# Loading expert weights in halves of 128 KB behind neighbouring heads of an attention kernel

### What is the reference?

```python
# cross attention, b = 4, n = 128, h = 16, d = 64; context of 2048 rows
sim = jnp.einsum('bhid,bhjd->bhij', q * scale, k)
attn = jax.nn.softmax(sim, axis=-1)
out = jnp.einsum('bhij,bhjd->bhid', attn, v)
...
# experts: w1 is (8, 128, 512), w2 is (8, 512, 128), float32
g = x_attn.reshape(MICRO_BATCHES, E, tpe, Dx)
h = jax.nn.gelu(jnp.einsum('metd,edf->metf', g, w1) + b1[None, :, None, :], approximate=False)
y = jnp.einsum('metf,efd->metd', h, w2) + b2[None, :, None, :]
out = jax.nn.gelu(y @ next_w + next_b, approximate=False)
```

### Which lines change?

Each load is split in two DMAs of 128 KB. The first half is asked for behind the transpositions of the head in `LOADS`, where the whole load was; the second half behind those of the next head. The count that ScalarE waits for doubles, so it still waits for the whole block.

```diff
-            def load_weights(n):
+            def load_weights(n, part):
...
-                dst = raw_of(k)[:, 512 * half:512 * half + 512]
+                dst = raw_of(k)[:, 512 * half + 256 * part:512 * half + 256 * part + 256]
                 if k < 4:
-                    sp.dma_start(dst, w1[n]).then_inc(S(f"w_in{k % 4}"), 16)
+                    sp.dma_start(dst, w1[n, :, 256 * part:256 * part + 256]).then_inc(S(f"w_in{k % 4}"), 16)
                 else:
-                    sp.dma_start(dst.rearrange("p (t n) -> p t n", t=FT),
-                                 w2[n - E].rearrange("(t p) n -> p t n", p=P)).then_inc(S(f"w_in{k % 4}"), 16)
+                    sp.dma_start(dst.rearrange("p (t n) -> p t n", t=FT // 2),
+                                 w2[n - E].rearrange("(t p) n -> p t n", p=P)[:, FT // 2 * part:FT // 2 * (part + 1)]).then_inc(
+                                     S(f"w_in{k % 4}"), 16)
 
             LOADS = (1, 3, 5, 7, 24, 26, 28, 30, 37, 39, 41, 43, 45, 47, 49, 51)
...
                 if i in LOADS:
-                    load_weights(LOADS.index(i))
+                    load_weights(LOADS.index(i), 0)
+                elif i - 1 in LOADS:
+                    load_weights(LOADS.index(i - 1), 1)
...
             def weight_scale(k):
 
-                act.wait_ge(S(f"w_in{k % 4}"), 32 * (k // 4 + 1))
+                act.wait_ge(S(f"w_in{k % 4}"), 64 * (k // 4 + 1))
...
             def weight_hi(k):
 
-                act.wait_ge(S(f"w_in{k % 4}"), 32 * (k // 4 + 1))
+                act.wait_ge(S(f"w_in{k % 4}"), 64 * (k // 4 + 1))
```

### What does the profiler show before the change?

The page is one execution under the profiler, slowest core; times in us unless marked ns, Lnnn a source line. Parts: engine busy times, 40 slices in busy tenths (PEclk is TensorE's granted clock), DMA queues, the critical chain, the costliest instruction groups (busy, mean ns, idle before and its releaser), DMA issues.

```text
span 446.1 us, 10363 instructions
## 1 busy us (share of the span) xinstructions
PE 428.9 (96%) x3951; PEld 310.2 (70%) x3951; DVE 393.4 (88%) x945; ACT 339.8 (76%) x440; POOL 327.9 (74%) x209
## 2 busy tenths in 40 slices
PE   4999999999999999999999999999999999998996
PEld 3875567567777776777777776767767667777765
DVE  5668899989999999999899799998799989998775
ACT  1487765898688798987888998879887796787463
POOL 1147659767777897877889988769998999888410
PEclk9999999999999999999999999999999999999999
DMA  8906999999999999999999999999999999997000
GB/s 268 384 16 124 176 198 176 177 167 166 180 170 200 199 154 183 211 206 205 203 189 215 179 197 206 214 207 196 200 209 197 204 179 202 204 189 116 4 2 25
DMA packets 274705, 79.12 MB, mean 177 GB/s; under 512 B 265359, under 2 KB 272352, under 8 KB 274272
## 3 DMA queue, kind: packets, MB, share of 16 engines
q1 hardware_dynamic: 272656, 76.36, 94.1%
q10 hardware_dynamic: 2000, 2.10, 1.5%
HBM read 11.60 MB, written 0.26 MB: 27 GB/s over the span
## 4 chain that ended last, share of the span: by engine, by line
PE 56%; DVE 32%; issue 4%; DMA 3%; ACT 3%; POOL 1%; SPq 0%; DVEq 0%; POOLq 0%; ACTq 0%
PE ps L1366 54%; DVE mx L952 13%; DVE cs L930 2%; DMA cs<-in_Wq 2%; DVE cx L945 2%; DVE osb L972 1%; DMA ring<-pl 1%; DVE osb L970 1%; DVE den L979 1%; DVE absorb L996 1%; DVE ql L1058 1%; ACT pw L568 1%; POOL pl L394 1%; DVE rden L981 1%; DVE cs L937 1%
## 5 line engine op out<-in xcount | busy, mean ns | idle before, releaser
L394 POOL TENSOR_TENSOR pl<-pw,ph 128x1024 f16<-128x1024 f32 x128 | 271.1, 2140 | 69.7 <-ACT ph L577 56.7
L568 ACT ACTIVATE pw<-ps,negm 128x1024 f32<-128x1024 f32 x128 | 135.6, 1111 | 66.6 <-DVE negm L956 66.6
L1366 PE MATMUL ps<-ring,cs 128*128 128x128 f16 (+1 forms) x2112 | 179.8, 243 | 2.3 <-DMA ring<-pl 1.4
L1366 PEld LDWEIGHTS ps<-ring,cs 128*128 128x128 f16 x2112 | 157.7, 98 | 14.9 <-DMA ring<-pl 1.5
L952 DVE TENSOR_REDUCE mx<-ps 128x1 f32<-128x1024 f32 x128 | 153.1, 1220 | 10.0 <-PE ps L1366 8.0
L1366 PE MATMUL ps<-cs,qh 128*128 128x512 f16 x512 | 141.8, 379 | 0.5 <-ACT pw L568 0.4
L577 ACT ACTIVATE ph<-pw 128x1024 f16<-128x1024 f32 x128 | 128.1, 1055 | 0.6 <-DMA ring<-ph 0.6
L1366 PEld LDWEIGHTS ps<-cs,qh 128*128 128x128 f16 x512 | 49.3, 98 | 51.1 <-issue 4.6
L1366 PE MATMUL ps<-cs,ql 128*128 128x512 f16 x256 | 76.1, 379 | 0.0
L1366 PEld LDWEIGHTS ps<-cs,ql 128*128 128x128 f16 x256 | 25.0, 98 | 30.2
L1366 PEld LDWEIGHTS ps<-wvo,osb 128*128 128x128 f32 x128 | 23.2, 190 | 11.7 <-DVE osb L972 4.5
(11 more groups left out here) (235 smaller groups left out, 397.7 us busy)
## 6 DMA issues: line engine op xcount, KB each, us to landing
cx<-in_ctx SPq DMA_DIRECT2D x3, 1024.0 KB, 12.4
cx<-in_w SPq DMA_DIRECT2D x8, 256.0 KB, 3.4
cs<-in_w SPq DMA_DIRECT2D x8, 256.0 KB, 3.6
cx<-in_ctx SPq DMA_DIRECT2D x2, 512.0 KB, 8.2
cs<-in_Wkv ACTq DMA_DIRECT2D x2, 512.0 KB, 9.9
ring<-ph SPq DMA_TRANSPOSE x64, 4.9
ring<-pl SPq DMA_TRANSPOSE x63, 4.6
cs<-in_Wo ACTq DMA_DIRECT2D x1, 512.0 KB, 13.5
```

The costliest lines, as they stand in the source:

```text
L394: G.tensor_tensor(pl[:, i % 2, keys], pw[:, unit % 4, :], ph[:, i % 2, keys], ALU.subtract).then_inc(S("pl_ready"), 1)
L568: A.activation(pw[:, unit % 4, :], region(unit), ACT.Exp, bias=negm[:, i:i + 1]).then_inc(S("p32_ready"), 1)
L1366: return T.matmul(o, a, b_, start=start, stop=stop, **k)
```

### How fast was the old version?

| what | value |
| --- | --- |
| median of 3 runs | 450.36 us (447.54 to 450.88) |
| profiled execution | 447.78 us, span 446.1 us |
| TensorE busy (PE) | 428.9 us, 96% |
| VectorE busy | 393.4 us, 88% |
| ScalarE busy | 339.8 us, 76% |
| GpSimd busy | 327.9 us, 74% |
| queue 1 packets, share of 16 DMA engines | 94.1% |
| one exponential of 128x1024 (L568) | 1111 ns |
| granted clock | 9 tenths or more in all 40 slices |

### Faster or slower?

Run time went up by 3.6%.

The changed kernel took 463.95 us (median of 4, 462.14 to 466.8), the kernel before beside it 449.3 us: ratio 1.0364, 95% interval 1.031 to 1.0419, so 3.6% slower. The two medians lie 14.7 us apart (3.3%), the two profiled executions 16.0 us (463.76 and 447.78 us); both are inside the interval. One execution of all that are told of here, 464.23 us of the kernel with the stops filled, fell in a slow state and is left out of that kernel's figures. The forecast was 460 us with 463.5 as its upper end: the direction was right, the forecast 4 us too low, and the time is 0.45 us above the range.

What follows compares the result with a forecast made beforehand. TensorE, busy 96% of the span, was taken as the bound; two stops of about 5.1 and 5.8 us sum to 10.9 us, less 1 to 1.5 returned, giving 460 us, range 456.5 to 463.5.

Steps and rivals of the forecast that it cites:

- ScalarE is stopped, and with it TensorE, because the second half of a head's scores needs the region that the exponential of the head before frees: Second half of a head's scores needs PSUM freed by the previous head's first exponential; late ScalarE stops TensorE within a head.
- The first stop is 5.1 us: Scaling behind head 49: late half starts 325.6, scaling 328.9, exponential done 331.1; TensorE's second half began near 325.9: about 5.1 us.
- The second stop is 5.8 us: Scaling behind head 53: starts at 353.1, exponential done 355.3, against TensorE's second half begun near 349.5: about 5.8 us.
- The 0.3 us taken off for a smaller load ahead: Late half for the scaling behind head 53: its start of 349.9 was put 0.3 us earlier for the smaller load ahead.
- What TensorE loses is the length of its stop: Behind heads 49 and 53: TensorE's loss was summed from the two stops, 10.9 us, with no further term for its pace.
- The lateness costs 10.9 us, less 1 to 1.5: Two TensorE stops sum to 10.9 us; the transposition queue draining and VectorE's side work return an estimated 1 to 1.5 us.
- The bytes stay the same: Expert loads: bytes unchanged, only the last half of each moves behind the next head's two transpositions; no size given.
- The scalings behind heads 29 and 33 lose spare time at no price: Scalings behind heads 29 and 33 lose one head of spare room, priced at zero; 1 us waits fit ScalarE's idle time.

Runs made afterwards that it cites:

- the kernel with the stops filled: The changed kernel with 80 and 32 small TensorE matmuls on unused columns before the second-half scores of heads 51 and 55; 458.92 us, ratio 1.0265.

### Why was the prediction right in direction and too small in size?

The measured outcome, 463.95 us or 3.6% slower (15 to 16 us), has two causes.

**The larger one: two halves come one head too late, and ScalarE holds up the whole pipeline.** The scalings behind heads 49 and 53 had no spare time before (each already waited 1 us). With only those two second halves moved behind the next head's transpositions, and all other loads whole and in place, the kernel took 458.29 us against 447.26 us, +11.0 us: TensorE stood still for 8.0 us in two stops, and by its rows lost 3.8 us more at its lower clock behind them. With all loads halved but those two not late it took 452.48 us, +5.2 us.

**The smaller one: sixteen more DMAs in a queue without room.** With sixteen DMAs of 1 KB added to the old kernel, which nothing waits for before the end, it took 452.75 us against 448.06 us, +4.7 us; with all loads in halves but both asked for behind the same head, 452.27 us against 447.26 us, +5.0 us.

Step by step:

- *ScalarE is stopped, and with it TensorE, because the second half of a head's scores needs the region that the exponential of the head before frees.* Right. In the changed kernel the scalings waited 6.81 and 3.59 us, and TensorE behind them 5.15 and 2.23 us.
- *The first stop is 5.1 us.* Measured 5.15 us, but the closeness is partly luck, as two terms missed in opposite ways. The late half was to start 0.3 us before TensorE stopped and to need 3.3 us from start to use; it started 0.5 us after (330.81, TensorE stopped at 335.43 - 5.15 = 330.28) and needed 2.5 us (333.31 - 330.81).
- *The second stop is 5.8 us.* Wrong: 2.23 us. The step took the start of head 52's low transposition from the old trace, where the queue was behind: it began at 346.86, 1.3 us after ScalarE had finished head 53's copy (343.55 + 2.00). After the first stop the queue had caught up, and in the changed kernel it began at 354.54, 2.5 us before that copy ended (355.00 + 2.00). So the late half started 4.6 us before TensorE stopped (356.43, against 363.22 - 2.23 = 360.99) and not 0.1 us after. A part of that was lost again: from start to use it took 4.2 us and not 3.5, and from the scaling to TensorE 2.6 us and not 2.2, as another ScalarE instruction, of 0.6 us, stands between the scaling and the exponential. The prediction named the drain as a gain of 1 to 1.5 us over both stops; this stop alone came out 3.6 us shorter. The 0.3 us taken off for a smaller load ahead was not there either: halves held the queue for 0.83 us on average, whole loads for 0.77.
- *What TensorE loses is the length of its stop.* This left out the clock. The granted clock fell to 0.50 in the first stop and was low again after the second. In the kernel with only the two late halves, the stretch from the first matmul after the first stop to the averages took 332.79 - 329.82 = 2.97 us and that after the second 360.01 - 357.55 = 2.46 us, where the same matmuls took 365.12 - 363.60 = 1.52 us at full clock with the stop filled; the averages took 3.49 and 3.53 us where 2.81 is their time at full clock. Together that is 2.4 + 1.4 = 3.8 us, and with the stops of 5.71 and 2.30 us it makes 11.8 us, beside the 11.0 us measured. With small matmuls of TensorE filling the second stop of the changed kernel but for 0.47 us, the pace stayed full there, and that kernel took 3 to 4 us less than the changed one, by intervals that touch. The Trainium skill, "TensorE: Matmul & The Clock Gate", section "Part 1: The HAM clock gate", says that an idle array is put to half rate and that its clock has only these two levels; the traces here agree, with 1.00 and 0.50 and pairs of 0.59 and 1.06 us.
- *The lateness costs 10.9 us, less 1 to 1.5.* The sum was nearly right, 9.4 to 9.9 against 11.0 us, but by luck, because two errors met: 3.6 us too much for the second stop, and nothing for the clock, which cost 3.8 us.
- *The bytes stay the same*, and the sixteen more DMAs have no term in the sum. This is the step that put the time outside the range: it stood at nothing and measured 4.7 to 5.2 us. The prediction counted the bytes and not the DMAs. Whole loads took 12.35 us of SyncE's queue, sixteen of them, 0.77 us each; the halves took 26.44 us, 32 of them, 0.83 us each (sums of the trace's durations). In the kernel before, SyncE's queue was already busy 94 to 97% of the time from head 24 to head 60, mostly with transpositions, so a part of these 14 us comes out as longer waits for `ring`: of GpSimd 21.1 us in place of 12.7, of ScalarE 8.3 in place of 0.6, of TensorE 4.3 in place of 1.4. The Trainium skill, "DMA: Bandwidth & Descriptors", section "Issuing engines are not separate DMA queues", calls the sequencer's time to start a DMA usually small beside the DMA itself. It is here too, 0.48 us beside 2.9 us to landing for 1 KB; what costs is that this time comes out of a serial queue that was full.
- *The scalings behind heads 29 and 33 lose spare time at no price.* Not shown to be free. The changed kernel had a wait of 2.0 us there and lost 3.2 us from head 34 to 36, but the kernel with sixteen small DMAs, whose loads were in place, lost 2.7 us at the same heads. With all halves asked for together it was 1.1 us there. Such differences are near what two executions of one program show (1.8 us), so what the later place costs was not separated from the queue's part.

The two causes add up within the noise (11.0 + 5.2 = 16.2 us), since the extra DMAs cost their time mostly ahead of the first stop, between heads 34 and 50, and the late halves from there on.

### What carries over to other kernels?

When a load is cut up, price the count as well as the bytes: take the time that one DMA holds its issuing queue from the trace, and ask whether the queue has that much free between the transfers that the bottleneck waits for. When a transfer is moved behind others on a queue, look at its least patient consumer: a load that is already waited for by 1 us has no head to give. A start time read from the old trace holds only until the first new stop; after that the queues may have caught up, and TensorE may run at its lower clock for a while, which belongs in the sum.

### What did the runs show of the hardware?

- The time that a DMA from SyncE held the queue hardly followed its size: on average 0.48 us for 1 KB in rows of 8 bytes (0.44 to 0.54), 0.83 us for 128 KB, 0.77 us for 256 KB (0.58 to 1.03). Halving saved none of it.
- Sixteen DMAs that nothing waits for before the end of the kernel, 16 KB in all, cost 4.7 us (1.0117, 1.0056 to 1.0177).
- A stop of TensorE of 5.15 us was followed by matmuls at half pace, 1.06 us a pair in place of 0.59; so was one of 2.23 us. Where small matmuls filled the second stop but for 0.47 us, the pace stayed full. The length of a short stop did not decide it: after a wait of 2.24 us for a transposition, in the kernel with all halves together, sixteen matmuls took 3.31 us; after one of 2.29 us, in the kernel with the sixteen small DMAs, they took 1.87 us.
